# A vision tower on one core: Newton roots on VectorE, mask sums spread over a group, and another order at the start of the expert stage

**Profile.** How to read it: one execution, slowest core, us unless ns; L and a number is a source line. 1 busy time by engine, 2 the same in 40 slices (tenths; PEclk the granted TensorE clock), 3 DMA queues, 4 the chain that set the end, 5 groups by cost and what they waited for, 6 DMA issues and landing times. The chain is left out here.

```text
span 1703.2 us, 24282 instructions
## 1 busy us (share of the span) xinstructions
PE 1501.5 (88%) x8815; PEld 723.6 (42%) x8815; DVE 1166.9 (69%) x1783; ACT 708.6 (42%) x850; POOL 481.6 (28%) x447
## 2 busy tenths in 40 slices
PE   4569999999999999999999999999999996089972
PEld 2234444444444444444444444444444343066661
DVE  5877788866787888667878886677566643157762
ACT  1124444453544444535444445354444543044441
POOL 4711222001024442010244410105100000747776
PEclk9669999999999999989999999999999997589996
DMA  8200000200000002000000000000000000235540
GB/s 306 50 1 1 1 1 1 51 1 1 26 7 11 10 12 65 1 1 26 5 9 7 7 11 1 1 26 20 8 1 1 1 1 25 57 101 141 140 112 1
DMA packets 35121, 53.12 MB, mean 31 GB/s; under 512 B 9391, under 2 KB 28360, under 8 KB 33468
## 3 DMA queue, kind: packets, MB, share of 16 engines
q1 hardware_dynamic: 26128, 42.79, 8.7%
q0 software_dynamic: 8640, 8.77, 1.7%
q10 hardware_dynamic: 236, 0.01, 0.0%
HBM read 27.81 MB, written 28.15 MB: 33 GB/s over the span
## 5 line engine op out<-in xcount | busy, mean ns | idle before, releaser
L1270 DVE TENSOR_REDUCE mx<-ps_sa 128x2 f32<-128x1024 f32 x512 | 621.7, 1223 | 263.6 <-PE ps_sa L646 247.1
L1016 ACT ACTIVATE p<-ps_sa 128x1024 f32<-128x1024 f32 x512 | 523.9, 1023 | 664.7 <-PE ps_sa L833 662.1
L752 PE MATMUL ps_o<-p,xn 128*64 128x512 f32 x2048 | 558.0, 624 | 0.5 <-ACT oT L968 0.3
L519 POOL DMA_INDIRECT slots_x<-xw,put_at x128 | 129.3, 1010 | 517.5 <-DVE put_at L1375 484.5
L825 PE MATMUL ps_sa<-q,xT 64*128 64x512 f32 x1024 | 254.4, 493 | 15.1 <-ACT p L1016 13.4
L646 PE MATMUL ps_sa<-xT,q 64*128 64x512 f32 x1024 | 217.2, 420 | 17.2 <-DVE mx L1270 14.3
L825 PEld LDWEIGHTS ps_sa<-q,xT 64*128 64x128 f32 x1024 | 96.4, 185 | 290.0 <-ACT p L1016 256.2
L833 PE MATMUL ps_sa<-q,xT 64*128 64x512 f32 x1024 | 207.9, 402 | 0.0
L827 PE MATMUL ps_sa<-q,xT 64*128 64x512 f32 x1024 | 204.7, 396 | 0.0
L752 PEld LDWEIGHTS ps_o<-p,xn 128*64 128x64 f32 x2048 | 102.1, 135 | 185.6 <-issue 178.1
L594 POOL DMA_INDIRECT out<-p,add_at x142 | 143.8, 1012 | 63.1 <-issue 39.7
(11 more groups left out here) (192 smaller groups left out, 1299.0 us busy)
## 6 DMA issues: line engine op xcount, KB each, us to landing
slots_x<-h SPq DMA_DIRECT2D x16, 650.0 KB, 9.6
h<-in_experts SPq DMA_DIRECT2D x72, 130.0 KB
xm<-slots_x SPq DMA_DIRECT2D x72, 130.0 KB
xh<-in_x SPq DMA_DIRECT2D x8, 528.0 KB, 6.1
xc<-in_x SPq DMA_DIRECT2D x8, 512.0 KB, 8.1
out<-h SPq DMA_DIRECT2D x4, 1024.0 KB, 4.2
out<-p,add_at POOLq DMA_INDIRECT x142
slots_x<-xw,put_at POOLq DMA_INDIRECT x128, 2.2
```

The source lines that it names most:

```text
L519: pool.indirect_dma_start(slots_x, bass.IndirectOffsetOnAxis(ap=at, axis=0), rows, None, bounds_check=E * CAP - 1, oob_is_err=False).then_ ...
L752: mm = pe.matmul(ps_o[D * i:D * (i + 1), :], xn[:, t // G % 2, 2 * j + i, :], p32[:, j % R32, i * 512:(i + 1) * 512], start=(j == 0), stop ...
L1016: act.activation(p32[:, j % R32, :], ps_s[:, 2 * (j % SB):2 * (j % SB) + 2, :], ACT.Exp, scale=SCALE).then_inc(p_ready, 1)
L1270: dve.tensor_reduce(mx[:, a % QT, 2 * (a // QT):2 * (a // QT) + 2], a_pair(base + p), AX.X, ALU.max).then_inc(a_used, 2)
```

**Old kernel.**

- time, median of 3 runs: 1703.26 us (1700.25 to 1706.14)
- the profiled execution's own time: 1704.95 us
- its span: 1703.2 us
- TensorE matmul busy: 1501.5 us (88%)
- VectorE busy: 1166.9 us (69%)
- ScalarE busy: 708.6 us (42%)
- GpSimd busy: 481.6 us (28%)
- maxima on VectorE (line 1270), 512 of them: 621.7 us, 1223 ns each
- exp on ScalarE (line 1016), 512 of them: 523.9 us, 1023 ns each
- indirect adds on GpSimd (line 594), 142 of them: 143.8 us, 1012 ns each

**Reference program.**

```python
h = tok(x)                                   # 3x3 involution with per-pixel taps, 4 images of 4096 tokens x 64
h = h + attn(layernorm(h))                   # one head; softmax(q k^T / 8) v, Wo; rows masked where
                                             # q[:, 0] == 0 or k[:, 0] == 0
h = h + ffn(layernorm(h))

def layernorm(x, eps=1e-5):
    m = mean(x); v = var(x)
    return (x - m) / sqrt(v + eps)

def ffn(h):                                  # 8 experts, top 1, capacity 1.25 * tokens / 8
    idx = argmax(softmax(x @ gate_w + gate_b))
    pos = (cumsum(one_hot, 0) * one_hot).sum(-1) - 1
    kept = pos < C
    buf = zeros(E, C, D).at[idx, pos].set(x, mode="drop")
    hmid = relu(buf @ w1 + b1)
    ybuf = hmid @ w2 + b2
    return nan_to_num(ybuf[idx, pos] * (prob * kept))
```

**Patch.** The eight root operations of ScalarE inside the groups are replaced by a Newton iteration on VectorE: a first guess by an integer shift and subtraction of the bits, then three rounds, in four parts of three operations, placed at given steps. The roots of the start and of the finish stay with ScalarE. The four mask sums of the next image stand at steps 2, 4, 12 and 14 of the group "keys" instead of 1 to 4. The queue of SyncE reads the row numbers of the first five chunks before it waits for the puts. In the expert loop TensorE forms the hidden product of a chunk, and turns out the chunk before, ahead of turning in the next chunk; ScalarE's order follows.

```diff
--- before.py
+++ after.py
@@ -120,6 +120,7 @@
     R32 = 4
     XR = 5
     EARLY = 24
+    MASK_AT = (2, 4, 12, 14)
     CHOOSE = 13
     QN = 8
 
@@ -467,16 +468,18 @@
                     e = sp.value_load(tile_at[0:1, 1, t:t + 1], min_val=0, max_val=E - 1)
                     sp.dma_start(wx[:, t % (2 * XR), :], experts[bass.ds(e, 1)].rearrange("a p w -> (a p) w")).then_inc(w_in[k % XR], 16)
 
-            def load_rows(k):
-                for i in range(2):
-                    t = 2 * k + i
-                    at = sp.value_load(tile_at[0:1, 0, t:t + 1], min_val=0, max_val=E * CAP)
+            def row_places(k):
+                return [sp.value_load(tile_at[0:1, 0, t:t + 1], min_val=0, max_val=E * CAP) for t in (2 * k, 2 * k + 1)]
+
+            def load_rows(k, places):
+                for i, at in enumerate(places):
                     sp.dma_start(xm[:, k % XR, 2 * i:2 * i + 2, :],
                                  slots_x[bass.ds(at, TILE), :].rearrange("(p a) d -> p a d", p=P)).then_inc(xm_in[k % XR], 16)
 
             wait_apart(sp, table_ready, 1)
             for k in range(XR):
                 load_weights(k)
+            ahead = [row_places(k) for k in range(XR)]
             for q in range(KT):
                 sp.wait_ge(put_done[q], 16 * QN * B)
             for k in range(CHUNKS):
@@ -484,7 +487,7 @@
 
                     wait_apart(sp, ym_ready, k + 1)
                     load_weights(k)
-                load_rows(k)
+                load_rows(k, ahead[k] if k < XR else row_places(k))
             sp.wait_ge(stored, 16 * B)
             sp.wait_ge(zero_out, 16 * FILLS)
 
@@ -906,11 +909,11 @@
 
             turn_in(0)
             for k in range(CHUNKS):
-                if k + 1 < CHUNKS:
-                    turn_in(k + 1)
                 hidden(k)
                 if k >= 1:
                     turn_out(k - 1)
+                if k + 1 < CHUNKS:
+                    turn_in(k + 1)
                 result(k)
             turn_out(CHUNKS - 1)
 
@@ -1020,18 +1023,12 @@
                         bank(im, g, kind, what, base)
                     if j == LAG - 1 and t > 0:
                         take_o(t - 1)
-                    if kind == "root" and j == 1:
-                        root(2 * im + 4, 0 if more else N, N + 2 * QN)
-                    if kind == "logits" and j == 8:
-                        root(2 * im + 3, N + 2 * QN, 2 * N)
-                    if kind == "last" and j == 4:
-                        root(2 * im + 5, N + 2 * QN, N + 3 * QN)
                 if kind == "logits":
                     exp_logits(im - 1)
 
             def finish(base):
                 take_o(B * G - 1)
-                root(2 * B + 4, N + 3 * QN, 2 * N)
+                root(KT, N + 3 * QN, 2 * N)
                 take_x2(B - 1, KT - 1, base - count["last"], "last")
                 exp_logits(B - 1)
 
@@ -1044,8 +1041,6 @@
 
             take_xm(0)
             for k in range(CHUNKS):
-                if k + 1 < CHUNKS:
-                    take_xm(k + 1)
                 act.wait_ge(hid_full, 4 * (k + 1))
                 if k >= 2:
                     act.wait_ge(yT_full, k - 1)
@@ -1054,6 +1049,8 @@
                     ins = act.activation(hid[:, k % 2, 0, here], ps_sa[:, 2 * (k % 2), here], ACT.Relu,
                                          bias=wx[:, (2 * k + i) % (2 * XR), 2 * P:2 * P + 1])
                 ins.then_inc(hid_a, 1)
+                if k + 1 < CHUNKS:
+                    take_xm(k + 1)
                 act.wait_ge(yT_full, k + 1)
                 for i in range(2):
                     here = slice(i * TILE, (i + 1) * TILE)
@@ -1182,6 +1179,18 @@
             def ln_inverse(nth, a, b):
                 dve.wait_ge(sd_ready, nth + 1)
                 ln.then(dve.reciprocal(inv[:, a:b], sd[:, a:b]))
+
+            def newton(a, b, part):
+
+                r, t, v = inv[:, a:b], sd[:, a:b], var[:, a:b]
+                if part == 0:
+                    ln.then(dve.tensor_scalar(t.bitcast(I32), v.bitcast(I32), 1, None, ALU.arith_shift_right))
+                    ln.did(dve.tensor_scalar(r.bitcast(I32), t.bitcast(I32), -1, 0x5F3759DF, ALU.mult, ALU.add))
+                    ln.then(dve.tensor_scalar(v, v, -0.5, None, ALU.mult))
+                    return
+                ln.then(dve.tensor_tensor(t, r, r, ALU.mult))
+                ln.then(dve.tensor_tensor(t, t, v, ALU.mult))
+                ln.then(dve.scalar_tensor_tensor(out=r, in0=t, scalar=1.5, in1=r, op0=ALU.add, op1=ALU.mult))
 
             def ln_scale(im, which, q):
                 v = ln_place(im, which, q)
@@ -1430,8 +1439,8 @@
 
                 if im == 0 and g == 0 and j in (2, 4, 6, 8):
                     mask(0, j // 2 - 1)
-                if kind == "keys" and 1 <= j < 5:
-                    mask(im + 1, j - 1)
+                if kind == "keys" and j in MASK_AT:
+                    mask(im + 1, MASK_AT.index(j))
                 if kind == "taps" and g >= 2:
                     if j == 1:
                         ln_mean(im + 1, 0, g - 2)
@@ -1458,11 +1467,13 @@
                         ln_squares(im, 1, j // 4 - 1)
                     if j in (7, 11):
                         ln_var(im, 1, j // 4 - 1)
-                    if j == 11:
-                        dve.sem_inc(var_ready, 1)
+                    if j == 12:
+                        newton(0 if more else N, N + 2 * QN, 0)
+                    if j == 13:
+                        newton(0 if more else N, N + 2 * QN, 1)
                 elif kind == "root":
-                    if j == 3:
-                        ln_inverse(2 * im + 4, 0 if more else N, N + 2 * QN)
+                    if j in (1, 2):
+                        newton(0 if more else N, N + 2 * QN, 1 + j)
                     if more and 3 <= j < 7:
                         ln_scale(im + 1, 0, j - 3)
                     if j in (7, 8):
@@ -1477,10 +1488,9 @@
                         ln_squares(im, 1, 2)
                     if j == first + 3:
                         ln_var(im, 1, 2)
-                        if kind == "last":
-                            dve.sem_inc(var_ready, 1)
-                    if kind == "last" and j == 6:
-                        ln_inverse(2 * im + 5, N + 2 * QN, N + 3 * QN)
+                    if kind == "last" and j == 4:
+                        for part in range(4):
+                            newton(N + 2 * QN, N + 3 * QN, part)
                         ln_scale(im, 1, 2)
                 elif kind == "logits":
                     if j == 5:
@@ -1490,9 +1500,12 @@
                         ln_squares(im - 1, 1, 3)
                     if j == 7:
                         ln_var(im - 1, 1, 3)
-                        dve.sem_inc(var_ready, 1)
+                    if j == 8:
+                        newton(N + 2 * QN, 2 * N, 0)
+                        newton(N + 2 * QN, 2 * N, 1)
                     if j == 9:
-                        ln_inverse(2 * im + 3, N + 2 * QN, 2 * N)
+                        newton(N + 2 * QN, 2 * N, 2)
+                        newton(N + 2 * QN, 2 * N, 3)
                         ln_scale(im - 1, 1, 2)
                         ln_scale(im - 1, 1, 3)
 
@@ -1547,7 +1560,7 @@
                 ln_squares(B - 1, 1, 3)
                 ln_var(B - 1, 1, 3)
                 dve.sem_inc(var_ready, 1)
-                ln_inverse(2 * B + 4, N + 3 * QN, 2 * N)
+                ln_inverse(KT, N + 3 * QN, 2 * N)
                 ln_scale(B - 1, 1, 3)
                 take_logits(base, 0, KT - 1)
```

**Predicted.** The prediction took TensorE to set the pace in attention and GpSimd in the expert loop. Masks 17, roots 8 and experts 3 sum to 28 us, from 1703.26 to 1675 us; range 1663 to 1688 us.

**Effect.** The kernel now needs 1.4% less time.

The changed kernel takes 1679.51 us (median of 4 runs, 1678.72 to 1680.11) where the kernel before took 1703.24 us in the same series: the ratio is 0.986, with a 95% interval of 0.9843 to 0.9878. The time lies in the forecast range, 4.5 us above the forecast's middle. In the series of the experiments the kernel before stands at 1704.11 us, the median of 13 runs, of which one, slow, took 5223.68 us and is not in the ratios.

A forecast was written before the change was run, and what follows sets the result against it.

The forecast's parts named there:

- The masks: Group before a new image: VectorE no longer waits for GpSimd's mask products; 5 to 7 us for each of three images.
- The guess that the clock takes part: Attention, group before a new image: more than the estimated 5 us is lost where TensorE's granted clock falls after the wait.
- The late sums: Attention, group before a new image: VectorE's later mask sums may give 2 us of the gain back.
- Roots in the four groups root: Attention, one such group per image: without two table loads and the root, exp comes 1.7 us earlier each.
- The 2.1 us: Attention stage: an exp follows the score product by some 2.1 us.
- The root of the group last: Last group of the last image: its root counted at 1.7 us too; with the four others about 8 us.
- The roots of the three groups logits: First group of each image after the first: VectorE late, Newton steps 2.9 us, about the loads' cost; nothing counted.
- The experts: Expert stage: only the start moves, by about 3 us; the loop is GpSimd's and gains nothing.
- The rival: Attention: 23 us of Newton work delays VectorE's maxima, waits drop TensorE's clock, mask gain eaten; about 1712 us; slower 0.03.

**Why the prediction was right, and where its terms were off.**

**The main cause.** The time fell because VectorE no longer waits, inside its in-order stream, for GpSimd's mask products. With one buffer, GpSimd could not begin a product (2.5 us for its two halves) before VectorE had summed the last one, and VectorE's next sum stood one step later; so VectorE stood still for about 1.55 us before each of three sums in three images, 14.0 us in all. Behind it stood the maxima that release TensorE's ring of banks. With the sums spread over the group alone, and nothing else changed, the kernel took 1685.85 us instead of 1704.11 us; with the sums left close together and a second buffer for the products it took 1684.73 us, with the same 30.6 us of VectorE work in the group. Of the 23.6 us by which the last exp came earlier, 16.0 us are the three groups of attention in which the mask is formed ("keys").

**The masks (17 us forecast, 15 to 20 us less up to 2 us): right.** The three groups gained 15.96 us. The guess that the clock takes part was right too. In the second image's group, TensorE first stood 0.99 us behind the late maxima, its next product took 0.78 us instead of 0.50 us, and the weighing after it 1.98 us instead of 1.08 us; the granted clock of the whole group was 0.86 in the mean, a mix of its two levels, 1.2 and 2.4 GHz. The changed kernel has the upper one there throughout (1.00). How far the clock falls differs: in the six such groups that were profiled with the wait (three in the kernel before, three in the kernel with the Newton roots alone) the mean was 0.86 to 0.96 and the group took 46.28 to 49.04 us; what decides between them is not shown. Where the mean was 0.96, the group took 46.29 us, 3.9 us more than after the change, of which 1.8 us are longer matmuls (43.07 against 41.24 us) and 2.1 us idle time. At 0.86 it took another 2.75 us. The late sums did give something back. The forecast had every product of GpSimd ready in time; the sum at step 14 still waits 0.34 us for one, and it delays the end of the group by 0.9 us, which the second buffer saves.

**Roots in the four groups root (1.7 us each forecast): right.** In these groups ScalarE took the root of the next layernorm between two exps. Without the loads, the step took 2.14 us from exp to exp (681.24 to 683.38 us in the second image) where it took 3.89 us. Three of the groups got shorter by 1.70 to 1.74 us each, and the first image's by 1.5 us more, where TensorE had run at the lower clock for a step after the late exp. That 1.5 us is not the change's: with the mask sums spread alone and the root still on ScalarE, this group took 42.27 us and not 43.80 us, and with two buffers for the mask products it was the third image's group that took 43.79 us. The 2.1 us that the forecast gave as the way from a product to its exp are the way from one exp to the next (695.69 to 697.84 us); the sum does not use them. On ScalarE, the Trainium skill ("ScalarE: Activation LUTs", "What ACT_TABLE_LOAD costs") has 1283 ns for a load and about 2.66 us for a switch with its drain. The trace agrees on the load, 1.28 us; two switches and the root kept exp away for 2.84 us in all, so the drain of 1380 ns is not to be seen here.

**The root of the group last (1.7 us forecast): wrong.** It gained nothing, 37.27 us before and 37.24 us after. TensorE had a logits product, the projection of a group and another logits product to do around that step, 1.06, 1.11 and 1.02 us, and never stood idle behind the loads: the step with the loads took 3.85 us and the next 2.85 us, and after the change they take 2.9 and 3.8 us. The step that failed was to price a late exp without asking what else TensorE had in its queue.

**The roots of the three groups logits (nothing forecast): mis-sized.** They lost 2.85 us, and more by a cleaner measure: with the mask sums spread alone, and these roots on ScalarE, the groups took 43.83, 43.81 and 43.83 us at a clock of 1.00, against 45.29, 45.29 and 45.28 us at the same clock in the changed kernel, 4.4 us. The forecast set the Newton steps against the loads, but the loads cost little there: VectorE is late at that place anyway (TensorE waits 1.44 us for its maxima), and in the third image the step took 4.30 us with the loads and 3.87 us without them. The twelve Newton steps, one every 0.2 us, then put off the scaling of the rows, and TensorE waited 1.62 us for it two steps later. With these three roots back on ScalarE, in the changed kernel, the groups took 43.79, 44.94 and 43.82 us instead of 45.3 us each, and the kernel 1676.76 us. So the Newton roots, forecast at 8 us, brought 6.9 us in the groups root and cost 4.4 us in the groups logits, 2.5 us in all, when the changed kernel is set against the one with the spread sums alone.

**The experts (3 us forecast): right in kind, too large.** The start of the adds moved 1.66 us closer to the last put. The first turn began 1.0 us earlier, as the row numbers were at hand. The other order may have brought the rest, 0.65 us (from the first turn to the first add are 14.23 us instead of 14.88 us), but that is not shown: in the kernel with two buffers for the mask products, which has the old order, the same way took 13.96 us, at a clock that rose earlier. In the new order the hidden product waits for ScalarE's copy of the turn it follows (0.85 us), a time that the second turn used to fill, and that second turn, 1.98 us long at the lower clock, now stands ahead of the second product instead. No run isolates this term; in the four kernels with the old expert loop the way from the last put to the first add was 20.07 to 21.07 us, in the two with the new one 19.41 and 19.44 us. From the first add on, the loop gains nothing, as forecast: 185.82 us before and 186.08 us after, and 185.8 to 186.3 us in the other four.

**The rival, a slower kernel at 1712 us by VectorE's added work.** The 1712 us stood there without a sum. VectorE's work did grow, by 13.2 us, but in the groups root and in the ones ahead of them (37.50 to 37.66 us before, 37.53 to 37.55 us after) the Newton steps fell into idle time. Only logits paid. The rival also had each wait bring the clock down; in the changed kernel's logits TensorE waits 1.44 and 1.62 us for VectorE, and the mean granted clock of these groups is 1.00.

**The sum.** 28 us were forecast and 23.7 us measured. In the profiled pair the masks gave 16.0 us, root 8.4, last nothing, logits -2.9 and the experts 1.7, 23.2 us together; the first group of all gave 2.5 us that belong to no part of the change, after a first exp 1.0 us later. The range of 25 us had room for the wrong root of last, for logits and for the experts; the forecast was right by its largest term, not by all of them.

**What to carry to other kernels.**

Look in an in-order stream for a wait on an engine that itself waits for that stream: a second buffer, or distance between the uses, removes it without removing work, and here either was worth 18 to 19 us of 1704, of which 16 to 19 us lie in the three groups with the wait. Price a late operation by what the bound engine still has queued at that step: the same pair of table loads cost 1.7 us where TensorE had nothing else, 0.4 us beside a late VectorE and nothing beside three small products. When work is moved from an engine to another, decide place by place: five of these eight roots belong on VectorE or do no harm there, and three were better on ScalarE, where they were.

**What was not expected of the hardware.**

A wait can cost more than the idle time that the trace shows for it. In the second image's group in which the mask is formed, TensorE's idle time was 1.80 us before (49.04 less 47.24) and 1.11 us after, a difference of 0.69 us, while the same 260 matmuls took 6.00 us longer at a mean granted clock of 0.86: in the slow matmuls went time that would else show as idle (the second wait for VectorE was 0.75 us long there). With the Newton roots alone the same group, with the same waits of VectorE and a second wait of 1.94 us, had 3.22 us idle (46.29 less 43.07) and matmuls only 1.83 us longer, at 0.96. On the queue of SyncE, ten row loads with their numbers read in between took 10.22 us, and 4.99 us with the numbers read beforehand: 0.52 us for each number, by the difference.
